# Message phase of a graph kernel: stacked edge tiles with a block-diagonal second layer, a segment mask in PSUM and a scan in four parts

### Which function is being tuned?

```python
def softplus_b05(x):
    z = BETA * x
    safe = jnp.where(z > THRESH, 0.0, z)
    return jnp.where(z > THRESH, x, 1.0 / BETA * jnp.log1p(jnp.exp(safe)))
h = softplus_b05(rbf @ W1 + b1) @ W2 + b2        # rbf: edges x 128, W1: 128 x 64, W2: 64 x 64
edge_f_new = edge_f @ W3 + b3                    # edge_f: edges x 64, W3: 64 x 64
m = new_node[src] * h + edge_f_new
out = jax.ops.segment_sum(m, dst, num_segments=N)
```

### What does the change do?

Two columns of edges are stacked on the partitions. The hidden layer writes column 2r to PSUM partitions 0 to 63 and column 2r+1 to 64 to 127, so that clamp, exponential, logarithm and join run on 128 partitions and on half as many tiles (`ZGROUPS` = 4 per chunk, with 4, 4, 4 and 1 pairs). The second layers are two products per pair, with `w2_twice` and `w3_twice`, which hold W2 (W3) in both diagonal blocks. Inputs are laid out to match. The segment mask is now made for 16 channels and lies in PSUM; the scan runs four times, over 16 channels each, with the same mask. Gathers take their indices from the resident table `m.sources`; they wait for messages per group of 4 columns, and report per 8 columns. The GpSimd and SyncE loops are unrolled. `LAG` counts hidden groups and is 3 (before: 6 groups of half the size). The search step now comes once per hidden group.

```diff
 PAIR_G = 2 * GROUPS
+PAIRS = K // 2
+ZGROUPS = -(-PAIRS // GROUP)
+PAIR_Z = 2 * ZGROUPS
 ROW = 496
...
-LAG = 6
+LAG = 3
...
+def pairs_in(z):
+
+    return min(GROUP, PAIRS - z % ZGROUPS * GROUP)
+
+
+def groups_of(z):
+
+    first = z // ZGROUPS * GROUPS + z % ZGROUPS * 2
+    return range(first, min(first + 2, (z // ZGROUPS + 1) * GROUPS))
+
+
...
         GC = GROUP * P
         KP = K * P
+        HP = PAIRS * P
         rbf = [sb(f"rbf{q}", [P, KP]) for q in range(2)]
-        spef = [sb(f"spef{q}", [P, KP]) for q in range(2)]
+        soft = [sb(f"soft{q}", [P, HP]) for q in range(2)]
+        edge = [sb(f"edge{q}", [P, HP]) for q in range(2)]
         rows = sb("rows1", [P, K, C])
         g = [sb(f"h_src{q}", [P, K, C]) for q in range(2)]
-        idx = [sb(f"idx1_{q}", [P, K], i32) for q in range(2)]
-        mask = [sb(f"mask1_{q}", [P, C, K + 1]) for q in range(2)]
...
-        zc = [sb(f"zc{q}", [C, GC]) for q in range(2)]
-        lg = [sb(f"lg{q}", [C, GC]) for q in range(2)]
+        zc = [sb(f"zc{q}", [P, GC]) for q in range(2)]
+        lg = [sb(f"lg{q}", [P, GC]) for q in range(2)]
...
-        z = [pb(f"z{q}", [C, GC]) for q in range(2)]
-        hw = [pb(f"hw{q}", [P, GROUP, 2 * C]) for q in range(2)]
-        turned = pb("turned1", [C, BANK])
-        tail_ps, link_ps = turned[:, 0:P], turned[:, P:2 * P]
-        carry_ps = pb("carry_ps", [P, BANK])[:, 0:C]
+        z = [pb(f"z{q}", [P, GC]) for q in range(2)]
+        hw = [pb(f"hw{q}", [P, BANK]) for q in range(2)]
+        F0 = GROUP * C
+        mask = [pb(f"mask1_{q}", [P, BANK])[:, 0:C // 4 * (K + 1)].rearrange("p (c t) -> p c t", t=K + 1) for q in range(2)]
+        tail_ps, link_ps = found[0][0:C, 0:P], found[0][0:C, P:2 * P]
+        carry_ps = found[1][:, 0:C]
...
+        quarters = [slice(n * C // 4, (n + 1) * C // 4) for n in range(4)]
...
+            def load_rbf(k):
+                if k >= 2:
+                    sp.wait_ge(s.z_ready, (k - 1) * ZGROUPS)
+                sp.dma_start(rbf[k % 2][:, :], d.rbf_t[:, k * KP:(k + 1) * KP]).then_inc(s.rbf_in[k % 2], 16)
+
+            def load_edge(k):
+                if k >= 2:
+                    sp.wait_ge(s.hw_ready, (k - 1) * GROUPS)
+                sp.dma_start(edge[k % 2][:, :], d.ef_t[:, k * HP:(k + 1) * HP]).then_inc(s.ef_in[k % 2], 16)
...
         @block.gpsimd
         def _(pool):
-            def gather(i, q, first, last=False):
-
-                if not first:
-                    pool.wait_ge(s.msg_ready, i * PAIR_G + (q - 1) * GROUPS)
-
-                pool.wait_ge(s.idx1_in[q], 16 * (i + 1))
-                pool.sem_inc(s.idx1_seen, 1)
+            pool.wait_ge(s.sources_in, 16)
+            for k in range(CHUNKS):
                 for t in range(K):
-
-                    arrived = s.last_in[t // GROUP] if last else s.gather1_in[q]
-                    nc.gpsimd.indirect_dma_start(g[q][:, t, :], None, d.h1_tab,
-                                                 bass.IndirectOffsetOnAxis(idx[q][:, t:t + 1], 0)).then_inc(arrived, 16)
-
-            gather(0, 0, True)
-            gather(0, 1, True)
-            with pool.Fori(1, CHUNKS // 2 - 1) as i:
-                gather(i, 0, False)
-                gather(i, 1, False)
-            gather(CHUNKS // 2 - 1, 0, False)
-            gather(CHUNKS // 2 - 1, 1, False, last=True)
+                    if k >= 2 and t % GROUP == 0:
+                        pool.wait_ge(s.msg_ready, (k - 2) * GROUPS + t // GROUP + 1)
+                    nc.gpsimd.indirect_dma_start(g[k % 2][:, t, :], None, d.h1_tab,
+                                                 bass.IndirectOffsetOnAxis(m.sources[:, k * K + t:k * K + t + 1], 0)).then_inc(s.gather1_in[k % 2][t // (2 * GROUP)], 16)
 
         @block.tensor
         def _(pe):
-            def hidden(i, j, first):
-
-                q, gi = j // GROUPS % 2, i * PAIR_G + j
-                if j % GROUPS == 0:
+            def hidden(i, zj, first):
+
+                q, gz = zj // ZGROUPS, i * PAIR_Z + zj
+                if zj % ZGROUPS == 0:
                     pe.wait_ge(s.rbf_in[q], 16 * (i + 1))
-                if not (first and j < 2):
-                    pe.wait_ge(s.sp_ready, gi - 1)
-                col, n = (j % GROUPS) * GC, size(j) * P
-                nc.tensor.matmul(z[j % 2][:, 0:n], m.w1h[:, :], rbf[q][:, col:col + n], start=True, stop=True).then_inc(s.z_ready, 1)
+                if not (first and zj < 2):
+                    pe.wait_ge(s.sp_ready, gz - 1)
+                n = pairs_in(zj) * P
+                for h in range(2):
+                    col = h * HP + zj % ZGROUPS * GC
+                    last = nc.tensor.matmul(z[zj % 2][h * C:(h + 1) * C, 0:n], m.w1h[:, :], rbf[q][:, col:col + n], start=True, stop=True)
+                last.then_inc(s.z_ready, 1)
...
-                pe.wait_ge(s.sp_ready, gi + 1)
+                pe.wait_ge(s.sp_ready, i * PAIR_Z + q * ZGROUPS + j % GROUPS // 2 + 1)
                 if not (first and j < 2):
                     pe.wait_ge(s.msg_ready, gi - 1)
                 out = hw[j % 2]
-                n = size(j)
-                for t in range(n):
-                    col = (j % GROUPS) * GC + t * P
-                    nc.tensor.matmul(out[:, t, :], spef[q][:, col:col + P], m.w23[:, :], start=(t == 0), stop=False,
+                for r in range(size(j) // 2):
+                    col, at = (j % GROUPS * 2 + r) * P, r * P
+                    nc.tensor.matmul(out[:, at:at + P], soft[q][:, col:col + P], m.w2_twice[:, :], start=(r == 0), stop=False,
                                      skip_group_check=True)
-                nc.tensor.matmul(out[:, 0:n, :].rearrange("p t c -> p (t c)"), m.bias_ones[:, :], m.bias_rows[:, 0:n * 2 * C],
+                    nc.tensor.matmul(out[:, F0 + at:F0 + at + P], edge[q][:, col:col + P], m.w3_twice[:, :], start=False, stop=False,
+                                     skip_group_check=True)
+                nc.tensor.matmul(out[:, :], m.bias_ones[:, :], m.bias_rows[:, :],
                                  start=False, stop=True, skip_group_check=True).then_inc(s.hw_ready, 1)
...
+                    if zj >= LAG - 1:
+                        for j in groups_of(zj - LAG + 1):
+                            messages(i, j, first)
                     elif not first:
-                        messages(i - 1, j - LAG + 1 + PAIR_G, False)
-                    if searching and j % 2 == 0:
-                        search(i - 1, j // 2, first_turn)
+                        for j in groups_of(zj - LAG + 1 + PAIR_Z):
+                            messages(i - 1, j, False)
+                    if searching and zj < WB:
+                        search(i - 1, zj, first_turn)
 
             pe.wait_ge(s.prepared, 1)
             pair(0, True)
...
             def spread_mask(k, q, first):
                 if not first:
-                    act.wait_ge(s.scan1_ready, k - 1)
-                nc.scalar.copy(mask[q][:, :, 1:], over_channels(m.same[:, bass.ds(k * K, K)])).then_inc(s.mask1_ready, 1)
+                    act.wait_ge(s.scan1_ready, 4 * (k - 1))
+                nc.scalar.copy(mask[q][:, :, 1:], over_channels(m.same[:, bass.ds(k * K, K)], C // 4)).then_inc(s.mask1_ready, 1)
...
+            def pair(i, first):
+                for zj in range(PAIR_Z):
+                    q = zj // ZGROUPS
+                    softplus(i, zj)
+
+                    if zj % ZGROUPS == 0:
+                        spread_mask(i * 2 + q, q, first)
+                    if zj % ZGROUPS == LAG - 1 and not (first and q == 0):
                         to_rows(i * 2 + q - 1, first)
-                    if j == LAG:
-                        spread_mask(i * 2 + 1, 1, first)
-                    if j == GROUPS + LAG and not last:
-                        spread_mask(i * 2 + 2, 0, False)
...
-            def message(i, j, first, last=False):
-
-                q, gi = j // GROUPS % 2, i * PAIR_G + j
-                t0 = (j % GROUPS) * GROUP
-                if last:
-                    dve.wait_ge(s.last_in[j % GROUPS], 16 * size(j))
-                elif j % GROUPS == 0:
-                    dve.wait_ge(s.gather1_in[q], 16 * K * (i + 1))
+            def message(i, j, first):
+
+                q, gi = j // GROUPS, i * PAIR_G + j
+                t0, n = j % GROUPS * GROUP, size(j)
+                z0 = j % GROUPS // 2
+                z1 = min((z0 + 1) * 2 * GROUP, K)
                 dve.wait_ge(s.hw_ready, gi + 1)
-                t1 = t0 + size(j)
-                out = msg[:, :, 1 + t0:1 + t1]
-                nc.vector.tensor_tensor(out, g[q][:, t0:t1, :].rearrange("p t c -> p c t"),
-                                        hw[j % 2][:, 0:t1 - t0, 0:C].rearrange("p t c -> p c t"), ALU.mult).then_inc(s.msg_scaled, 1)
+                dve.wait_ge(s.gather1_in[q][z0], 16 * (z1 - z0 * 2 * GROUP) * (i + 1))
+                out = msg[:, :, 1 + t0:1 + t0 + n]
```

(167 more changed lines are left out.)

56 lines of the change are left out of this document (20 added, 36 removed).

### What did one profiled run look like?

One profiled execution on the slowest core, in us unless ns is written; L12 is line 12 of the kernel. 1 busy time (PEld: TensorE's weight loads), 2 busy tenths in 40 slices (PEclk: granted clock), 3 DMA queues, 4 the chain that ended last, 5 costly groups with the idle time before them and its releaser, 6 DMA issues. The chain is left out here.

```text
span 4713.7 us, 26727 instructions
## 1 busy us (share of the span) xinstructions
PE 2073.8 (44%) x6449; PEld 974.3 (21%) x6449; DVE 3147.7 (67%) x3501; ACT 1812.0 (38%) x1469; POOL 3565.5 (76%) x3380
## 2 busy tenths in 40 slices
PE   3767765555555655555612222222222222223325
PEld 1333322222222322223600000000000000000004
DVE  5766655555555655546438777877778777877777
ACT  2333333333333333333224434444343444444432
POOL 5777777777777777776777777777777777777764
PEclk8887877777777777777556666566666666566666
DMA  5445454544444544543123333333333333333322
GB/s 177 140 140 155 134 153 148 144 143 148 140 147 148 145 142 148 147 141 109 53 68 125 126 127 107 118 125 126 121 105 125 126 126 109 116 125 126 126 89 72
DMA packets 176008, 599.97 MB, mean 127 GB/s; under 512 B 70224, under 2 KB 70604, under 8 KB 157407
## 3 DMA queue, kind: packets, MB, share of 16 engines
q1 hardware_dynamic: 67313, 433.45, 27.3%
q0 software_dynamic: 107904, 165.16, 14.0%
q10 hardware_dynamic: 750, 0.93, 0.1%
HBM read 379.96 MB, written 219.34 MB: 127 GB/s over the span
## 5 line engine op out<-in xcount | busy, mean ns | idle before, releaser
L392 POOL DMA_INDIRECT h_src<-h_tab,idx x1612 | 1704.0, 1057 | 519.7 <-issue 483.6
L927 POOL DMA_INDIRECT ah_src<-tab,sources x1612 | 1709.1, 1060 | 491.1 <-issue 491.1
L1137 PE MATMUL zb_ps<-b_run,ident 128*128 128x496 f32 x416 | 290.2, 788 | 1600.1 <-DMA ah_src<-tab,sources 1600.1
L427 PE MATMUL hw<-w,spef 128*128 128x128 f32 x3224 | 556.9, 324 | 569.8 <-DVE msg L603 569.1
L479 ACT ACTIVATE lg<-zc 64x512 f32<-64x512 f32 x434 | 260.0, 599 | 1103.8 <-DVE zc L577 1093.6
L413 PE MATMUL z<-rbf,w1h 128*64 128x512 f32 x868 | 539.0, 709 | 323.5 <-DVE spef L586 247.5
L427 PEld LDWEIGHTS hw<-w,spef 128*128 128x128 f32 x3224 | 473.6, 225 | 989.1 <-issue 658.6
L600 DVE TENSOR_TENSOR msg<-h_src,hw 128x256 f32<-128x256 f32 x434 | 235.9, 544 | 614.9 <-DMA h_src<-h_tab,idx 611.7
L955 ACT COPY rows<-den 128x1984 f32<-128x1984 f32 x52 | 197.9, 3805 | 815.6 <-DVE num L1066 815.6
L577 DVE TENSOR_SCALAR zc<-z,b1h 64x512 f32<-64x512 f32 x434 | 305.6, 704 | 285.4 <-PE z L413 277.7
L1137 PEld LDWEIGHTS zb_ps<-b_run,ident 128*128 128x128 f32 x416 | 101.1, 258 | 1864.3 <-issue 1058.7
(11 more groups left out here) (211 smaller groups left out, 3117.6 us busy)
## 6 DMA issues: line engine op xcount, KB each, us to landing
rbf<-in_rbf_t SPq DMA_DIRECT2D x62, 1664.0 KB
s<-rows SPq DMA_DIRECT2D x52, 1984.0 KB, 7.8
spef<-in_ef_t SPq DMA_DIRECT2D x62, 832.0 KB, 7.0
v<-zeros SPq DMA_DIRECT2D x62, 832.0 KB
s<-rows SPq DMA_DIRECT2D x62, 832.0 KB, 3.5
vin<-v SPq DMA_DIRECT2D x52, 992.0 KB, 10.4
h_src<-h_tab,idx POOLq DMA_INDIRECT x1612, 2.4
ah_src<-tab,sources POOLq DMA_INDIRECT x1612
```

What stands on the lines that cost most here:

```text
L392: nc.gpsimd.indirect_dma_start(g[q][:, t, :], None, d.h1_tab, bass.IndirectOffsetOnAxis(idx[q][:, t:t + 1], 0)).then_inc(arrived, 16)
L427: nc.tensor.matmul(out[:, t, :], spef[q][:, col:col + P], m.w23[:, :], start=(t == 0), stop=False, skip_group_check=True)
L927: nc.gpsimd.indirect_dma_start(g[k % 2][:, t, :], None, d.tab2, bass.IndirectOffsetOnAxis(m.sources[:, k * K2 + t:k * K2 + t + 1], 0)).the ...
L1137: nc.tensor.matmul(zb[:, part, 1:], m.ident[:, :], b_run[q][:, part, 1:], start=True, stop=False)
```

### How fast was the old version?

| what | value |
|---|---|
| median of 3 runs (lowest to highest) | 4719.56 us (4717.26 to 4724.69) |
| profiled execution, its own time | 4715.51 us |
| profiled execution, span | 4713.7 us |
| GpSimd busy over the span | 3565.5 us (76%) |
| VectorE / TensorE / ScalarE busy | 3147.7 / 2073.8 / 1812.0 us |
| first gather of the message phase starts at | 31.00 us |
| first gather of the node phase starts at | 2240.52 us |
| mean granted TensorE clock, 1300 to 2100 us | 0.73 |
| clamp, softplus join, message product (one, page) | 704, 695, 544 ns |
| hidden product and second-layer product on TensorE (one, page) | 709, 324 ns |

### What happened to the run time?

Run time went down by 2.3%.

| what | before | changed |
|---|---|---|
| median of 4 runs (lowest to highest), us | 4718.41 (4710.19 to 4724.69) | 4608.34 (4603.32 to 4615.79) |
| ratio to before, 95% interval | | 0.9773 (0.976 to 0.9785) |
| profiled execution: its own time / span, us | 4715.51 / 4713.7 | 4611.16 / 4609.3 |
| first gathers: busy / idle before them, us | 1704.0 / 519.7 | 1528.7 / 583.0 |
| first gather of the node phase starts at, us | 2240.52 | 2128.53 |

What follows compares the result with a forecast made beforehand. The prediction took GpSimd's serial gathers to bound the message phase: 4719.6 us, less 174 for the standstill beside the scan and 2 for the index load, plus 12 for the search, gives 4555 us, range 4530 to 4615.

Steps and rivals of the forecast that it cites:

- The bound: Message phase: GpSimd issues 1612 gathers one after another, 1704.0 us busy plus 483.6 us issue, hardly any wait for messages.
- Why GpSimd is freed: Scan in the message phase: its mask in PSUM ends GpSimd's standstill, about 2.74 us in each of 62 chunks, some 174 us.
- The turn of TensorE and VectorE: Message phase without the search: 27 to 31 us per chunk, to stay below GpSimd's bound of 32.2 us.
- The mis-sized term: Chunks with the search: 8 products of 413 ns per turn add some 6 us per chunk; 12 us lost in all.
- The rival that was named: Every chunk: two groups per turn on two `hw` buffers serialise TensorE and VectorE, 36 to 39 us, near 4800 us; slower: 0.04.
- What the stacked tiles and the rest of the change brought: Halved softplus tiles in the message phase: save VectorE several us per chunk, but off the path.
- The first gather: Start of the kernel: the index load ahead of the gathers goes, about 2 us.

### Why was the prediction right, and its one term that was not?

Forecast: 4555 us (4530 to 4615). Measured: 4608.34 us, so the direction and the range held, the range by 7 us only; the likeliest value was 53 us too low, nearly all of it by one term.

**The bound was read rightly.** The message phase runs at GpSimd's pace, 1612 gathers one after another. Their busy time fell from 1704.0 to 1528.7 us, by 175.3 us, where 174 us were forecast, and the time followed wherever messages came in time: with the PSUM mask and the four-part scan put alone into the old kernel it took 4562.06 us against 4728.83, 167 us less.

**Why GpSimd is freed was read rightly too, but not in full.** The prediction took it that the PSUM operand does it, from a 4.42 us scan in the second phase that let gathers pass. All 548 gathers that began within such scans there took 0.95 us or less, so this step stands, though an uncut scan over a PSUM mask was not run in the message phase. What the prediction left out is that the cut into four parts frees much by itself: with four parts over an SBUF mask in the old kernel the gathers' busy time was 1602.6 us, 101.4 us less than before, and the mask in PSUM took off the 75.2 us that were left. A gather that meets such a scan is held until the running VectorE instruction ends, so a shorter instruction holds it for less: one that met the 3.76 us scan took 3.68 us and ended 0.74 us after it, and two that met 1 us parts took 1.54 and 1.59 us and ended 0.75 us after their parts. The Trainium skill, page "SBUF — State Buffer", section "SBUF: two separate sides", says that VectorE and GpSimd share a port pair as an exclusive lock, held for a whole instruction, and that a VectorE operation with two SBUF inputs takes it against a GpSimd operation that reads SBUF. The traces agree with such a lock: the gathers were held to the end of the scan or part with both inputs in SBUF, and beside scans with the mask in PSUM they took 0.94 us.

**The turn of TensorE and VectorE fits without the search.** Forecast 27 to 31 us per chunk; measured 29.1 us in the 12 chunks that catch up, under GpSimd's 32.4 us. After the search the changed kernel's clock was no higher (0.59 from 1000 to 2000 us, against 0.74 before), and the gathers waited 9.8 us in all from 680 us on: in this kernel the low clock cost time only where the search made the turns of a chunk longer than its gathers.

**The mis-sized term is the search's price: "14 chunks may lose 1 to 4 us each; I put down 12 us".** The 12 us lie below even 14 times 1 us. Measured: 39.9 us a chunk over those 14, 7.5 us above GpSimd's pace. About 105 us of delay (14 x 7.5) built up, of which the faster chunks that follow win back some 40 us (12 x 3.3). GpSimd waited 82.0 us for messages, 74.7 us more than before; 10.3 us of that stood before as its own issue time (483.6 against 473.3), so the search cost 64.4 us where 12 were put down. The search had been priced by its products in the old kernel, 413 ns each, where 41 of 49 sets of eight ran at the full clock, in 1.8 us. In the changed kernel 35 of the 49 sets ran at the lower, where one took 3.43 us, and two second-layer groups took up to 5.1 us (2.54 us from one to the next) instead of 2.8 us.

**The main cause of the shortfall is TensorE's lower clock in a serial turn.** In each turn TensorE stands for 1.4 to 3.8 us behind clamp, count, join and message; its granted clock in the search fell from 0.81 and 0.78 to 0.64 and 0.69, and the turn (11.58 us) grew past what fits. It was shown with the search products made twice, the extra set in the gap: with more work and nothing taken out of the turn the kernel took 4540.16 us against 4715.99 for the kernel before, 176 us less, ratio 0.9627 where the change as it stands has 0.9773, clock 0.92 and 0.81, waits 10.1 us. Moving the search into the gap (4558.55 us, ratio 0.9637) or the messages to the front of VectorE's turn (4555.68 us, ratio 0.963) cures it too. In both the clock rose as well, so what a shorter turn would bring at an unchanged clock stays open. The Trainium skill, page "TensorE: Matmul & The Clock Gate", section "HAM oscillation — how this bites in real kernels", says of a loop that waits for DMA between its groups of products that the wait makes the gate take the clock back to half. This trace agrees, with VectorE in the place of the DMA: behind a pause of 3.79 us two second-layer products took 0.80 us, where two took 0.49 us behind one of 1.37 us.

**The rival that was named** (TensorE and VectorE bound in every chunk at 36 to 39 us, 4800 us) did not come true: so slow a pace was seen in 14 chunks of 62 only, at 39.9 us, with the search and the lower clock on top; outside the search GpSimd's pace held.

**What the stacked tiles and the rest of the change brought: nothing measurable.** The mask and scan alone reach a ratio of 0.9644 (0.9628 to 0.966), the full change with its turn mended 0.9627 to 0.9637. The whole change cut VectorE's busy time from 3147.7 to 2882.5 us, where it wasn't the bound.

Some small things. The first gather starts 1.1 us earlier (29.9 us), not 2. The first gather of the node phase comes 112.0 us earlier, but the span is only 104.4 us shorter; the later gathers were busy 7.5 us longer (1716.6 against 1709.1 us), for a reason that wasn't sought.

### What carries over to other kernels?

When GpSimd issues gathers and is the bound, look at which VectorE instructions lie over its long ones: put one of their inputs in PSUM or, where that can't be done, cut them short. Before an engine is relieved or the bound is made faster, write down one turn of the loop as a chain through all engines, with the pauses of TensorE in it, and price its products at the lower clock as well: here the difference was 3.43 against 1.79 us for the same eight products. And try the small part of a change by itself: ten new lines gave all of the gain.

### What did the runs show of the hardware that was not expected?

- A scan with all operands in SBUF that is cut into four parts of 1.04 us costs the gathers 101 us less than one of 3.76 us, over 62 chunks, since a gather is held to the end of the part it meets and no longer (it ends 0.75 us after that). The four parts together take 3.90 to 3.95 us.
- Products whose result is thrown away can pay: with 392 more of them (784 search products instead of 392) the granted clock in the first search stretch went from 0.64 to 0.92 and the kernel gained what it had lost.
